# Sums of a tree-structured scan move between VectorE, TensorE and GpSimd, roots turn into Newton steps, and the order of work is written anew

## The chip, the cores and the metric

One Trainium2 chip, all 8 of its cores, each with its own share of the work and no traffic between them. The metric is the device time of the slowest core in microseconds (us). Everything is fp32. In the trace one fp32 multiplication of TensorE shows as two MATMUL rows (and two weight loads), so "x16" there is eight multiplications.

## What is computed

The reference is one layer over x of 4 x 1024 x 128: a normalization with shift and scale, an attention part that is a recurrence, and a mixture of experts. The part around the change, cut to what matters:

```python
r, k, v, a, b, w, g = projections of h and of h one step before      # 16 heads of 8
def step(S, ins):                                                     # S: 8 x 8 for each head
    Sa = einsum('bhvk,bhk->bhv', S, a_t)
    S = S * exp(w_t) + Sa[..., None] * b_t + v_t[..., None] * k_t
    return S, einsum('bhvk,bhk->bhv', S, r_t)
o = scan(step, 0, ...)
normed = (gm - mu) * rsqrt(var + 6.4e-4)                              # by head
x = x + ga * ((normed * gn_w + gn_b) * g @ W_o + b_o)
h = layernorm(x) * (1 + cb) + sb
out = shared expert(h) + sum over 8 experts, top 2 weights            # 128 -> 512 -> 128, silu
```

## The kernel before

Each core takes one half (512 steps) of one batch row. The state has to be carried from step 0, so a core computes the recurrence for 8 tiles of 128 steps: tiles 0 to 3 give only the state, tiles 4 to 7 (the own tiles) give output. A core of the first half masks the state after tile 3.

**The scan of a tile.** A tile is cut into 16 chunks of 8 steps. Within the chunks a tree of three levels joins neighbours of 1, 2 and 4 steps for all chunks at once. At each level `pool_q{l}` on GpSimd (L945, L946) multiplies Q and K vectors with B, `pe_sq{l}` on TensorE adds over the 8 channels of a head with a block matrix of ones, `dve_rank{l}` on VectorE (L1161, L1165) multiplies the scores with vectors into the tile `terms_kq`, `pool_dkq{l}` (L998) adds the decayed term, and `dve_kq{l}` on VectorE (L1193) sums the 2, 3 or 5 terms of each number into the new Q and K. The next level needs them. Own tiles have the same chain for the outputs: `pool_p{l}` (L958, L959), `pe_sp{l}`, `dve_rankp{l}` (L1172), `dve_scores{l}` (L1186), `pool_dp{l}` (L1009), `dve_p{l}` (L1199). All orders of elements of the K/Q products are given by `products`, `over_s`, `over_o` and `terms_by_sum`; `KQ_LATE = 0` makes every tile use the order "by sum, then group, then place" over numbers that lie packed by pair.

After the tree SyncE (`sp_send`) spreads K and Q to `ops` by 8 DMAs. Then the transition matrix of each chunk is made: products into `m_terms` (`dve_m`, L1212, for tiles 0 to 4, `pool_m`, L1025, for tiles 5 to 7; `pool_diag`, L1016, adds the diagonal as a ninth term) and their sum over nine terms on VectorE (`dve_mr`, L1218). `sp_send_m` spreads the matrices to `moves` by 8 more DMAs. The input of each chunk is made from v and K products (`pool_u`, L1033), summed by eight multiplications with the identity on TensorE (`pe_u`, into `ps_u`) and copied by ScalarE (`act_u`, L832). With both at hand VectorE walks the chunks: `dve_move` (L1232) and `dve_add` (L1239), 16 pairs a tile, 128 in all, one after the other. For own tiles `dve_copy`, `pool_s` (L1042) and `dve_o` (L1253) give the output in two halves.

**Behind the scan** of an own tile: `pe_center`, `act_center`, `pe_var`, `dve_var`, `dve_ginv` (a reciprocal, L1260), `act_gn` (a square root on ScalarE, L843), `pe_gn`, `dve_gn`, `dve_gate`, `pe_wo`, then the second normalization (`dve_x2` to `dve_inv2`, `act_ln2`, a square root, L847, `dve_ln2`), `act_h2`, the router (`dve_rt_...`), and nine experts: `pe_hidden` (4 multiplications), `act_silu` (4, L877), `pe_down` (4), `dve_expert` (L1350, L1353, L1356), then the store.

**The order.** Each engine works through its own list in order. The dict `PLAN` gives each step of each engine a due time; `steps(engine)` sorts by it, and the sorted list alone is what counts: the numbers make no engine wait. Waits are semaphores (`wait_ge`). `pe_warm0` and the 63 `pe_warm` multiply zeros (`nothing`) into `ps_u`; they fill TensorE's queue at chosen places and wait only for `u_ready`. The experts rotate through three PSUM banks, and two of these are the tree's: the first expert (`n_ == 0`) waits for the last projections, the third (`n_ == 2`) for `rank_p2` and `gv2` of all own tiles, the last of which is tile 7. `gv2` is signalled by `dve_scores2`.

```python
                if step == "pe_hidden":
                    n_ = own(t) * (EXPERTS + 1) + part
                    if n_ == 2:
                        pe.wait_ge(ev("rank_p2"), OWN)
                        pe.wait_ge(ev("gv2"), OWN)
```

All functions that the diff touches are nested in `build`; L562 is the one line through which all multiplications go, so they are told apart by their tiles.

Of the kernel before, what the change touches and what calls it, by code (L numbers as in the profile page):

```python
# [9 lines left out]
HEADS, K = 16, 8  # L10
# [45 lines left out]

PLAN = {
    "act_center": [116.33, 133.54, 151.9, 170.67],
    "act_cond": [3.12],
    "act_dec": [13.5, 20.38, 25.41, 31.61, 36.23, 43.13, 50.49, 72.57],  # L60
    "act_g": [34.87, 44.81, 47.97, 55.45],
    "act_gate": [36.52, 45.15, 48.53, 55.79],
    "act_gates": [14.25],
    "act_gn": [118.16, 136.2, 154.87, 173.32],
    "act_gnc": [116.51, 133.36, 151.72, 170.49],
    "act_h1": [10.34, 16.35, 21.42, 25.99, 31.23, 39.37, 45.93, 51.18],
    "act_h2": [123.75, 143.8, 162.53, 182.1],
    "act_k": [12.86, 19.74, 24.55, 30.27, 35.55, 49.16, 54.14, 72.39],
    "act_ln1": [7.49, 16.09],
    "act_ln2": [122.15, 141.27, 159.93, 179.58],  # L70
    "act_mix": [7.65, 8.69, 8.98, 10.03, 10.73, 11.01, 11.3],
    "act_norm": [16.17, 23.09, 28.81, 33.2, 41.06, 58.4, 62.84, 74.65],
    "act_qb": [13.79, 19.46, 25.7, 30.75, 35.95, 50.8, 56.32, 72.09],
    "act_r": [33.41, 44.45, 48.35, 66.83],
    "act_rt_copy": [131.31, 150.38, 169.66, 201.47],
    "act_rt_logit": [127.38, 146.36, 165.54, 185.11],
    "act_rt_relu": [124.67, 145.34, 164.09, 183.67],
    "act_rt_tanh1": [128.61, 147.61, 166.17, 185.74],
    "act_rt_tanh2": [130.2, 149.5, 168.4, 189.03],
    "act_silu": [126.24, 127.47, 128.71, 132.22, 133.76, 137.69, 138.85, 142.66, 144.2, 146.47, 148.36, 150.58, 152.42, 156.35, 157.51, 161.32,  # L80
        162.93, 164.4, 166.27, 168.5, 170.88, 174.81, 175.97, 177.15, 180.96, 182.51, 183.97, 185.88, 187.9, 189.67, 191.45, 193.2, 195, 196.75,
        198.55, 200.31],
    "act_sq": [13.22, 19.92, 24.75, 30.47, 35.25, 42.85, 50.21, 70.3],
    "act_u": [39.07, 53.67, 60.36, 75.62, 91.38, 103.35, 116.03, 145.65],
    "act_v": [14.07, 20.2, 25.24, 27.32, 35.05, 44.63, 48.15, 55.25],
    "act_w": [13.04, 19.28, 25.06, 31.05, 35.75, 42.65, 50.01, 71.89],
    "act_xn": [7.93, 8.31, 9.26, 9.65, 16.73, 17.12, 20.66, 21.04],
    "dve_add": [44.27, 44.77, 45.55, 46.46, 47.34, 47.84, 48.42, 48.99, 51.69, 52.19, 53.57, 54.38, 56.15, 57.93, 59.14, 60.05, 61.09, 61.76, 62.37,
# [1323 lines left out]
```

## Time and profile before

| | us |
|---|---|
| median of 3 runs (lowest, highest) | 222.39 (222.21, 222.65) |
| the profiled execution, its own time | 221.5 |
| its span on the slowest core (core 6); all cores | 219.8; 217.3 to 219.8 |
| busy in the span: TensorE, VectorE, ScalarE, GpSimd | 183.8, 155.2, 116.7, 108.1 |
| mean granted clock of TensorE, core 6; all cores | 0.946; 0.938 to 0.961 |

How to read it: times are from the start of the span. An engine counts as busy while an instruction of it runs; loading weights (PEld) runs beside TensorE's multiplications (PE). DVE is VectorE, ACT ScalarE, POOL GpSimd, SP SyncE. The granted clock is the share of 2.4 GHz; 0.5 is the lower of its two levels.

### The profile page before, as it was taken

What the parts mean: (1) busy time and instruction counts of PE and PEld (TensorE: products, weight loads), DVE (VectorE), ACT (ScalarE), POOL (GpSimd) and SP (SyncE); (2) the same over time, 40 slices, a digit from 0 to 9 for tenths busy, and PEclk for the clock granted to TensorE, in tenths of its full rate; (3) what the DMA queues carried; (4) which work ended last, traced back from release to release, by engine and by line L of the source; (5) the groups of instructions that cost most, each with busy time, mean ns of one, the idle gap of its engine ahead of it and who ended that gap; (6) DMA issues with size and microseconds to landing.
All of it is one profiled execution on the core that took longest, in us unless ns stands there. A gap on an engine that the chain in (4) does not pass through costs nothing. (4 is left out here: it accounts for less than half of the span.)

```text
span 219.8 us, 4570 instructions; the slowest of 8 cores (217.3 to 219.8 us)
## 1 busy us (share of the span) xinstructions
PE 183.8 (84%) x1294; PEld 163.0 (74%) x1294; DVE 155.2 (71%) x629; ACT 116.7 (53%) x317; POOL 108.1 (49%) x217
## 2 busy tenths in 40 slices
PE   1998999799956887866378298999999899999994
PEld 1997787678854676655168196799989899989993
DVE  7335454989778989898988969999899653415212
ACT  5588989474251070000000104689959978996662
POOL 6013777999698999989699323371101100000000
PEclk9999999999978996999857859999999999999999
DMA  5889424157437463156373241506000000000000
GB/s 115 235 362 305 151 71 125 36 137 205 128 89 190 111 166 83 42 164 178 88 205 107 55 136 49 147 23 170 4 12 0 3 0 12 6 0 12 3 0 12
DMA packets 21816, 21.62 MB, mean 98 GB/s; under 512 B 2720, under 2 KB 21152, under 8 KB 21536
## 3 DMA queue, kind: packets, MB, share of 16 engines
q1 hardware_dynamic: 21504, 21.21, 34.8%
q8 instruction: 10, 0.16, 0.3%
q10 hardware_dynamic: 288, 0.13, 0.3%
q14 instruction: 14, 0.11, 0.2%
HBM read 6.39 MB, written 0.26 MB: 30 GB/s over the span
## 5 line engine op out<-in xcount | busy, mean ns | idle before, releaser
L877 ACT ACTIVATE late<-bank,vec 128x128 f32<-128x128 f32 x144 | 40.7, 374 | 8.1 <-PE bank L562 7.7
L562 PE MATMUL bank<-mul,ones_hd 128*128 128x128 f32 (+2 forms) x72 | 28.0, 480 | 13.6 <-POOL mul L946 8.1
L562 PE MATMUL bank<-late,w 128*128 128x128 f32 x288 | 37.8, 279 | 1.8 <-DVE x_tok L1353 1.7
L562 PE MATMUL bank<-w,late 128*128 128x128 f32 x288 | 37.7, 279 | 0.4 <-ACT late L877 0.2
L562 PEld LDWEIGHTS bank<-late,w 128*128 128x128 f32 x288 | 34.4, 192 | 3.0 <-DVE x_tok L1353 1.7
L562 PEld LDWEIGHTS bank<-w,late 128*128 128x128 f32 x288 | 34.5, 192 | 1.2 <-ACT late L877 0.7
L562 PE MATMUL bank<-nothing 128*128 128x128 f32 x162 | 28.4, 335 | 4.5 <-DVE nothing L1081 4.5
L562 PEld LDWEIGHTS bank<-nothing 128*128 128x128 f32 x162 | 27.4, 251 | 5.9 <-DVE nothing L1081 4.5
L1239 DVE TENSOR_REDUCE bank<-terms 128x8 f32<-128x72 f32 x128 | 29.4, 230 | 1.6
L832 ACT ACTIVATE terms<-bank 128x128 f32<-128x128 f32 x8 | 3.2, 403 | 49.8 <-DVE bank L1239 45.4
L1232 DVE TENSOR_TENSOR terms<-bank,moves 128x64 f32<-128x64 f32 x128 | 27.8, 217 | 1.6
L562 PEld LDWEIGHTS bank<-mul,ones_hd 128*128 128x128 f32 x72 | 11.9, 207 | 20.2 <-POOL mul L946 13.0
L1042 POOL TENSOR_TENSOR o_terms<-state_own,moves 128x512 f32<-128x512 f32 x8 | 8.6, 1080 | 30.0 <-DVE state_own L1246 30.0
L1353 DVE SCALAR_TENSOR_TENSOR x_tok<-bank,rt_w,x_tok 128x128 f32<-128x128 f32 x28 | 9.8, 349 | 18.4 <-PE bank L562 18.2
L1033 POOL TENSOR_TENSOR u_terms<-v,ops 128x1024 f32<-128x1024 f32 x8 | 19.0, 2372 | 3.0 <-issue 2.0
L562 PE MATMUL bank<-u_terms,ident 128*128 128x128 f32 x128 | 17.3, 292 | 3.1 <-POOL u_terms L1033 3.0
L562 PE MATMUL bank<-h,w_prev 128*128 128x128 f32 x96 | 19.1, 280 | 0.8 <-DVE o_terms L1148 0.4
L562 PEld LDWEIGHTS bank<-u_terms,ident 128*128 128x128 f32 x128 | 16.1, 205 | 3.8 <-POOL u_terms L1033 3.7
L562 PE MATMUL bank<-h,w_cur 128*128 128x128 f32 x96 | 18.6, 275 | 0.0
L1165 DVE TENSOR_TENSOR terms_kq<-bank,send 128x128 f32<-128x128 f32 (+1 forms) x32 | 14.2, 477 | 5.7 <-PE bank L562 5.7
L562 PEld LDWEIGHTS bank<-h,w_prev 128*128 128x128 f32 x96 | 14.6, 192 | 1.9 <-issue 1.1
L945 POOL TENSOR_TENSOR mul<-send 128x64 f32<-128x64 f32 (+2 forms) x24 | 12.8, 532 | 5.1 <-DVE send L1193 2.9
(173 smaller groups left out, 336.9 us busy)
## 6 DMA issues: line engine op xcount, KB each, us to landing
ops<-send SPq DMA_DIRECT2D x64, 128.0 KB, 2.5
w<-in_w SPq DMA_DIRECT2D x2, 2304.0 KB, 13.3
moves<-send SPq DMA_DIRECT2D x32, 128.0 KB, 2.4
moves<-send SPq DMA_DIRECT2D x32, 64.0 KB, 2.1
x_tok<-in_x SPq DMA_DIRECT2D x2, 256.0 KB, 4.8
late<-in_w SPq DMA_DIRECT2D x2, 256.0 KB, 5.3
late<-in_wmod SPq DMA_DIRECT2D x1, 256.0 KB, 5.6
out<-x_tok SPq DMA_DIRECT2D x4, 64.0 KB, 1.6
```

Source lines behind the costliest of these rows:

```text
L562: return pe.matmul(out, lhs_t, rhs, start=start, stop=stop)
L832: act.activation(terms[t % 2][:, :, :, K], ps_u.rearrange("p (c k) -> p c k", k=K), ACT.Copy).then_inc(ev("u_ready"), 1)
L877: act.activation(hid[n_ % 2][:, m, :], ps_ffn[n_ % 3][:, m * N:(m + 1) * N], ACT.Silu, bias=vec[:, BE1 + part * HB + m:BE1 + part * HB + m ...
L945: pool.tensor_tensor(products(mul[l][:, 0, 0, :], t, l), over_s(q_r, l), over_o(b_l, l), ALU.mult).then_inc(ev(f"mul_q{l}"), 1)
L1033: pool.tensor_tensor(u_terms[:, :, :].rearrange("p l (c k) -> p c k l", k=K), vals, keys, ALU.mult).then_inc(ev("u_mul"), 1)
L1042: pool.tensor_tensor(to, state, pulled, ALU.mult).then_inc(ev("s_terms"), 1)
L1165: dve.tensor_tensor(to, products(score[:, part], t, l), over_o(by, l), ALU.mult).then_inc(ev(f"rank_kq{l}"), 1)
L1232: dve.tensor_tensor(terms[t % 2][:, part, :, 0:K], state, by, ALU.mult).then_inc(ev("moved"), 1)
L1239: dve.tensor_reduce(slot(n_ + 1), terms[t % 2][:, part, :, :], AX.X, ALU.add).then_inc(ev("state_ready"), 1)
L1353: dve.scalar_tensor_tensor(out=to, in0=y, scalar=rt_w[t % 2][:, part:part + 1], in1=to, op0=ALU.mult, op1=ALU.add).then_inc(ev("y_acc"), 1)
```

## The change

1. **K and Q sums of tiles 3 to 6** go from VectorE (`dve_kq`) to TensorE (`pe_kq{l}`: 2, 3 and 5 multiplications with the identity) and a copy on ScalarE (`act_kq{l}`). For these tiles the terms lie packed by sum. For tiles 0, 1, 2 and 7 the sums stay on VectorE, and the products are computed in the order by pair, as those of the P chain are.
2. **Transition sums of tiles 2 to 6** go from `dve_mr` to TensorE (`pe_ms`, nine multiplications into `ps_m`, the next 128 columns of `ps_u`'s bank) and a copy on ScalarE (`act_m`). For tiles 5 and 6 the products are laid out source by source, packed for each of the nine; for tiles 2 to 4 they stay nine to a number, and TensorE reads every ninth.
3. **v K sums of tiles 5 to 7** go from TensorE and ScalarE to GpSimd: `pool_ua`, three additions that fold eight terms to four, two and one (128x512, 128x256, 128x128), the last one into `terms`.
4. **Roots of tiles 5 to 7**: reciprocal and square root are replaced by a first guess from the bits and Newton steps on VectorE, 11 instructions on 128x16 (`dve_groot`) and 8 on 128x1 (`dve_lroot`). `act_gn` becomes a copy, `act_ln2` goes. Tile 4 keeps its square roots.
5. **The order**: all due times are new, and with them the order on every engine. The 63 `pe_warm` are gone; `pe_warm0` stays. Tile 7's projections and tree now stand later against the other tiles' steps. The two first experts and their down projections stand ahead of `pe_sp2` of tile 7.

The diff, cut to its core:

```diff
+U_LATE = 5
+KQ_PE = (3, 4, 5, 6)
+M_PE = (2, 3, 4, 5, 6)
+ROOT_LATE = PRE + 1
+ROOT_BITS = 1597463007.0
+GN_STEPS = [12 if t >= ROOT_LATE else 2 for t in range(PRE, TILES)]
+LN2_STEPS = [12 if t >= ROOT_LATE else 5 for t in range(PRE, TILES)]
...
+        ps_m = bank[1][:, N:2 * N]
...
+        def terms_of_moves(t):
+            if t in M_PE and t >= M_LATE:
+                return m_terms[:, :, :].rearrange("p n l -> p (n l)").rearrange("p (l n) -> p n l", n=N)
+            return m_terms[:, :, :]
...
-            if t < KQ_LATE:
+            if t in KQ_PE:
                 return ap.rearrange("p (s g o) -> p s g o", s=2 ** l, o=2 ** l)
-            return ap.rearrange("p (g o s) -> p s g o", o=2 ** l, s=2 ** l)
+            return pairs(ap, l)
...
+                if step == "pe_ms":
+                    m_multiplied(pe, t)
+                    pe.wait_ge(ev("m_diag"), t + 1)
+                    bank_read()
+                    for i in range(L + 1):
+                        last = mm(ps_m, ident[:, :], terms_of_moves(t)[:, :, i], start=i == 0, stop=i == L)
+                    last.then_inc(ev("m_sum"), 1)
...
                     if step == f"act_kq{l}":
-                        act.wait_ge(ev(f"kq_sum{l}"), t + 1)
+                        act.wait_ge(ev(f"kq_sum{l}"), KQ_PE.index(t) + 1)
+                        wait(act, f"mul_p{l}", 2 * (own(t) + 1))
+                        if l > 0:
+                            wait(act, f"rank_p{l - 1}", own(t) + 1)
...
+                if step == "act_m":
+                    act.wait_ge(ev("m_sum"), M_PE.index(t) + 1)
+                    act.activation(region(t, M0), ps_m, ACT.Copy).then_inc(ev("m_ready"), 1)
...
+                if step == "pool_ua":
+                    n_ = t - U_LATE
+                    if part == 0:
+                        pool.wait_ge(ev("u_mul"), t + 1)
+                        pool.tensor_tensor(u_terms[:, 0:4, :], u_terms[:, 0:4, :], u_terms[:, 4:8, :], ALU.add).then_inc(ev("u_fold"), 1)
+                    if part == 1:
+                        pool.tensor_tensor(u_terms[:, 0:2, :], u_terms[:, 0:2, :], u_terms[:, 2:4, :], ALU.add).then_inc(ev("u_fold"), 1)
+                    if part == 2:
+                        pool.tensor_tensor(terms[t % 2][:, :, :, K], left, right, ALU.add).then_inc(ev("u_ready_late"), 1)
...
+            def root_seed(y, x):
+                return dve.tensor_scalar(y.bitcast(I32), x.bitcast(I32), -0.5, ROOT_BITS, ALU.mult, ALU.add)
...
+                if step == "dve_groot":
+                    x, half, y, t1 = gn_var[:, m, :], gn_half[:, m, :], gn_inv[:, m, :], gn_tmp[:, m, :]
+                    if part == 0:
+                        root_seed(y, x).then_inc(ev("gn_step"), 1)
+                    elif part == 1:
+                        dve.tensor_scalar(half, x, -0.5, None, ALU.mult).then_inc(ev("gn_step"), 1)
+                    elif part % 3 == 2:
+                        dve.tensor_tensor(t1, y, half, ALU.mult).then_inc(ev("gn_step"), 1)
+                    elif part % 3 == 0:
+                        dve.tensor_tensor(t1, t1, y, ALU.mult).then_inc(ev("gn_step"), 1)
+                    else:
+                        dve.scalar_tensor_tensor(out=y, in0=t1, scalar=1.5, in1=y, op0=ALU.add, op1=ALU.mult).then_inc(ev("gn_step"), 1)
```

## Rows read from the trace of the kernel before

**Rows 1.** Windows, busy us (x instructions), PEclk, DMA; last: TensorE's zeros

```profile
47.50:137.40 89.90, 67.39 (x376) 54.49 (x375) 78.55 (x308) 17.52 (x46) 71.15 (x133) 0.87 0.48 126
137.40:216.80 79.40, 76.76 (x642) 73.32 (x641) 48.40 (x223) 62.95 (x191) 10.05 (x7) 1.00 0.10 27
...
47.50:137.40 89.90, 18.67 (x102) 18.04 (x102) 0.00 (x0) 0.87 0.48 126
```

**Rows 2.** Timeline (start, us, engine, line, operation): first state step, `dve_scores2` of tile 7, experts

```profile
47.54 0.22 DVE L1232 TENSOR_TENSOR terms<-bank,moves 128x64 f32<-128x64 f32 x1
...
136.71 0.41 DVE L1186 TENSOR_TENSOR o_terms<-bank,v 128x256 f32<-128x256 f32 x1
...
136.46 2.03 PE L562 MATMUL bank<-late,w 128*128 128x128 f32 x16
```

**Rows 3.** Groups by form, VectorE: busy us, mean ns, idle before

```profile
L1218 DVE TENSOR_REDUCE send<-m_terms 128x128 f32<-128x1152 f32 x8 | 10.7, 1343 | 0.0
...
L1165 DVE TENSOR_TENSOR terms_kq<-bank,send 128x256 f32<-128x256 f32 x16 | 9.3, 627 | 1.9 <-PE bank L562 1.9
L1193 DVE TENSOR_REDUCE send<-terms_kq 128x128 f32<-128x640 f32 x8 | 6.5, 809 | 0.0
...
L1193 DVE TENSOR_REDUCE send<-terms_kq 128x128 f32<-128x384 f32 x8 | 4.4, 552 | 0.5 <-POOL mul L959 0.4
L1193 DVE TENSOR_REDUCE send<-terms_kq 128x128 f32<-128x256 f32 x8 | 3.3, 412 | 0.0
...
L1172 DVE TENSOR_TENSOR terms_p<-bank,send 128x256 f32<-128x256 f32 x4 | 1.7, 414 | 0.0
```

**Rows 4.** Groups by form, GpSimd

```profile
L1033 POOL TENSOR_TENSOR u_terms<-v,ops 128x1024 f32<-128x1024 f32 x8 | 19.0, 2372 | 3.0 <-issue 2.0 <-DMA ops<-send 1.0
L1042 POOL TENSOR_TENSOR o_terms<-state_own,moves 128x512 f32<-128x512 f32 x8 | 8.6, 1080 | 30.0 <-DVE state_own L1246 30.0
...
L1025 POOL TENSOR_TENSOR m_terms<-send,ops 128x1024 f32<-128x1024 f32 x3 | 7.0, 2348 | 0.0
...
L945 POOL TENSOR_TENSOR mul<-send 128x256 f32<-128x256 f32 x8 | 5.9, 733 | 1.4 <-DVE send L1193 1.4
...
L958 POOL TENSOR_TENSOR mul<-send 128x256 f32<-128x256 f32 x4 | 2.6, 640 | 0.0
...
L958 POOL TENSOR_TENSOR mul<-send 128x128 f32<-128x128 f32 x4 | 1.8, 454 | 0.0
```

**Rows 5.** Timeline of GpSimd: `pool_dp2` of tile 7, idle time in brackets

```profile
130.64 0.31 POOL L1009 TENSOR_TENSOR terms_p<-send,lam 128x64 f32<-128x64 f32 x1 [6.74 <-issue]
```

**Rows 6.** Timeline: one u sum on TensorE, one copy on ScalarE

```profile
101.70 2.05 PE L562 MATMUL bank<-u_terms,ident 128*128 128x128 f32 x16 [0.53 <-POOL u_terms L1033]
...
157.48 0.40 ACT L832 ACTIVATE terms<-bank 128x128 f32<-128x128 f32 x1
```

**Rows 7.** Groups by form, ScalarE, from 137.4 to 216.8 us

```profile
L877 ACT ACT_TABLE_LOAD x6 | 7.7, 1283 | 0.1
L843 ACT ACT_TABLE_LOAD x3 | 3.8, 1283 | 0.1
L847 ACT ACT_TABLE_LOAD x3 | 3.8, 1283 | 0.1
```

**Rows 8.** Timeline of VectorE: two dependent small steps of tile 5's router

```profile
160.85 0.15 DVE L1325 TENSOR_REDUCE rt_sum<-rt_inv 128x1 f32<-128x8 f32 x1
...
161.12 0.14 DVE L1329 TENSOR_SCALAR rt_tot<-rt_sum 128x1 f32<-128x1 f32 x1
```

**Rows 9.** Timeline: the last `dve_o` and `pe_center` of tile 7

```profile
172.71 1.22 DVE L1253 TENSOR_REDUCE o<-o_terms 128x64 f32<-128x1024 f32 x1 [0.38 <-POOL o_terms L1042]
...
183.36 0.39 PE L562 MATMUL bank<-o,center 128*128 128x128 f32 x2
```

**Rows 10.** Windows of TensorE alone: busy us, PEclk, DMA share, GB/s

```profile
125.00:130.00 5.00, 4.37 (x18) 0.51 0.75 203
130.00:135.00 5.00, 4.13 (x20) 0.81 0.01 2
```

More of the change, by code:

```diff
@@ L73 @@
[L73 to L82, printed above, removed]
@@ new lines @@
+    "dve_scores2": [65.61, 83.41, 103.17, 120.84],
+    "dve_start": [0.6],
+    "dve_stat": [5.83, 6.04, 6.32, 6.52, 12.54, 12.74, 13.14, 13.34],
+    "dve_stat2": [107.07, 129.28, 147.69, 166.89],
+    "dve_var": [103.63, 121.83, 142.2, 161.45],
+    "dve_var2": [107.66, 130.29, 148.7, 167.4],
+    "dve_x2": [106.73, 128.95, 147.37, 166.57],
+    "dve_zero": [0.66],
+    "pe_center": [102.14, 120.07, 140.7, 159.95],
+    "pe_down": [115.74, 116.86, 124.52, 125.4, 128.73, 129.62, 132.29, 133.4, 136.66, 137.77, 139.79, 142.94, 143.83, 147.23, 148.12, 150.78, 151.89,
+        155.02, 156.13, 157.91, 160.17, 162.19, 165.08, 166.44, 169.1, 170.21, 173.34, 174.45, 176.23, 178.92, 179.81, 182.47, 183.36, 186.02,
+        186.91, 188.37],
@@ new lines @@
+    "pe_kq1": [44.77, 60.07, 67.64, 86.55],
+    "pe_kq2": [51.13, 66.04, 74.63, 96.41],
+    "pe_late": [12.69, 17.35, 23.25, 28.46, 34.56, 42.92, 48.87, 92.29],
+    "pe_mod": [9.24],
+    "pe_ms": [52.7, 68.35, 78.21, 89.08, 108.64],
+    "pe_norm": [17.13, 23.03, 28.24, 33.86, 38.73, 48.64, 67.15, 93.88],
+    "pe_r": [50.66, 52.24, 73.86, 97.52],
+    "pe_rt_hidden": [111.59, 134.28, 152.78, 171.1],
+    "pe_rt_logit": [112.42, 135.55, 154.8, 173.12],
+    "pe_rt_turn": [118.82, 139.56, 158.82, 187.82],
[6 rows of a table added]
@@ new lines @@
+    "pe_ss": [14.33, 19.65, 25.53, 30.47, 35.95, 44.3, 60.78, 91.85],
+    "pe_turn": [9.7, 14.06, 20.12, 24.77, 30.94, 39, 45.48, 65.34],
+    "pe_turn2": [110.64, 133.17, 151.67, 169.99],
+    "pe_u": [36.71, 45.96, 61.71, 75.76, 84.65],
+    "pe_var": [103.05, 120.98, 141.83, 161.08],
+    "pe_warm0": [3.42],
+    "pe_wo": [106.05, 128.29, 146.79, 166],
[3 rows of a table added]
+    "pool_diag": [15.88, 40.21, 48.43, 57.72, 73.02, 83.56, 104.26, 114.65],
[9 rows of a table added]
+    "pool_m": [85.42, 106.22, 130.3],
+    "pool_ones": [3.6],
@@ L243 @@
          "pe_hidden": EXPERTS + 1, "act_silu": EXPERTS + 1, "pe_down": EXPERTS + 1, "dve_expert": EXPERTS + 1}
-FROM_FIRST = ["dve_bcopy", "dve_m"] + [f"{e}_kq{l}" for e in ("pe", "act") for l in range(LEVELS)]
+TILES_OF = {"pe_ms": M_PE, "act_m": M_PE, "dve_mr": [t for t in range(TILES) if t not in M_PE]}
+TILES_OF.update({f"{e}_kq{l}": KQ_PE for e in ("pe", "act") for l in range(LEVELS)})
+TILES_OF.update({f"dve_kq{l}": [t for t in range(TILES) if t not in KQ_PE] for l in range(LEVELS)})
+FIRST = {"dve_bcopy": 0, "dve_m": 0, "pe_u": 0, "act_u": 0, "dve_ginv": PRE, "dve_inv2": PRE, "act_ln2": PRE}
@@ L254, in steps @@
             parts = PARTS.get(name, 1)
-            first = 0 if name in FROM_FIRST else TILES - len(when) // parts
-            found += [(at, name, first + i // parts, i % parts) for i, at in enumerate(when)]
+            first = FIRST.get(name, TILES - len(when) // parts)
+            tiles = TILES_OF.get(name, range(first, TILES))
+            found += [(at, name, tiles[i // parts], i % parts) for i, at in enumerate(when)]
     return [step[1:] for step in sorted(found)]
 def build(nc, x_d, w_d, vec_d, cond_d, wmod_d, bo_d, wr1_d, wr2_d, w1_d, w2_d, be2_d, out_d):
-    F32, U32 = mybir.dt.float32, mybir.dt.uint32
+    F32, U32, I32 = mybir.dt.float32, mybir.dt.uint32, mybir.dt.int32
     ALU, ACT, AX = mybir.AluOpType, mybir.ActivationFunctionType, mybir.AxisListType
@@ L571, in project, with bank_read @@
                 return last
-            summed = 0
+            summed, moved = 0, 0
+            def bank_read():
+                wait(pe, "u_ready", summed)
+                wait(pe, "m_ready", moved)
             for step, t, part in steps("pe"):
@@ L670, in _ @@
                     pe.wait_ge(ev("u_mul"), t + 1)
-                    wait(pe, "u_ready", t)
+                    bank_read()
                     for i in range(L):
@@ L1033, in _ @@
                     pool.tensor_tensor(u_terms[:, :, :].rearrange("p l (c k) -> p c k l", k=K), vals, keys, ALU.mult).then_inc(ev("u_mul"), 1)
+                if step == "pool_ua":
[4 more added lines that the diff above has]
+                    if part == 1:
+                        pool.wait_ge(ev("u_fold"), 2 * n_ + 1)
+                        pool.tensor_tensor(u_terms[:, 0:2, :], u_terms[:, 0:2, :], u_terms[:, 2:4, :], ALU.add).then_inc(ev("u_fold"), 1)
+                    if part == 2:
+                        pool.wait_ge(ev("u_fold"), 2 * n_ + 2)
+                        wait(pool, "state_ready", (t - 1) * C)
+                        left, right = [u_terms[:, i, :].rearrange("p (c k) -> p c k", k=K) for i in range(2)]
+                        pool.tensor_tensor(terms[t % 2][:, :, :, K], left, right, ALU.add).then_inc(ev("u_ready_late"), 1)
                 if step == "pool_s":
```

314 lines of the change are left out of this document (174 added, 140 removed), and 98 rows, old and new, of the table PLAN.

## The prediction

> **What bounds the kernel now.** I read the stages first, then the queues, then single waits. The windows cut the span (219.8 us) at the start of the third expert of the first own tile. After the cut, for 79.40 us, TensorE is busy 76.76 us at granted clock 1.00 [rows 1]: it bounds this stretch. Ahead of the cut it does not: 67.39 of 89.90 us, of which 18.67 us are multiplications of zeros [rows 1], while VectorE is busy 78.55 us and GpSimd 71.15 us. The third expert stands behind tile 7's scan tree, because its PSUM bank is the tree's: the row of 136.46 us holds the second and third expert, the third from about 137.4, and the tree's `dve_scores2` ends at 137.1 [rows 2]. So the end is the time T of tile 7's tree, plus TensorE's queue behind it, R = 79.4 us, plus 3.0 us of tail (the last expert accumulation, two steps and the store), which no edit touches.
>
> The profiled execution took 221.5 us around a span of 219.8; the median of the runs is 222.39, so I add differences to 222.39.
>
> **VectorE up to T.** From its first state step (47.54) to `dve_scores2` it issues 305 instructions in 89.6 us, busy 87% of it [rows 1, 2]. Two kinds of sum leave it: twelve K/Q sums (tiles 3 to 6: 4 x (0.41 + 0.55 + 0.81) = 7.1 us) and five transition sums (5 x 1.34 = 6.7 us) [rows 3]: 13.8 us. But the new order puts other work ahead of the same point: 16 state steps (16 x 0.22 = 3.5 [rows 2]), one `dve_o` (1.2 [rows 9]), a copy (0.2), two expert accumulations (0.7) and tile 4's router (16 small ones at 0.14 to 0.2 [rows 8], 2.9), less one `dve_p2` (0.4, as a reduction half as wide as the 0.81 row): 8.1 us. For tiles 0, 1, 2, 7 the rank products change from the order by sum, 0.627 us for 128x256, to the order by pair, which the P products have now, 0.414 [rows 3]: 8 x 0.213 = 1.7 us less. Net 7.4 us less, in elapsed time between 6.8 (305 rows add up to 97.2 us in 89.6) and, if the idle time shrinks in proportion to 78.55 busy, 8.5.
>
> **GpSimd up to T.** Its queue grows: the folds of tile 5 (a 128x512 addition like the 1.08 row, a 256 like the 0.64 to 0.73 rows, a 128 like the 0.45 row: 2.3 us), the first fold of tile 6 (1.1) and two `pool_s` (2.2) come ahead of tile 7's last products, two small ones (0.7) go behind. The Q products of four tiles take the pair order, 0.733 to 0.640 us for 128x256 and by the same share some 0.06 for the half-size ones: 8 x 0.15 = 1.2 less [rows 4]. Sum +3.6 us. Against it stands a hole of 6.74 us, up to 130.64, in which it waited for tile 7's P chain on VectorE, which was busy with tile 4's output and normalization [rows 5]. In the new order that chain is done long before tile 7's tree; with the hole filled, T moves by -3.1, unfilled by +3.6. VectorE says -6.8 to -8.5. The later engine decides, yet both have idle time in this stretch (11 and 19 us); I take -5, between the two queues, and keep -8.5 and +3.6 as ends.
>
> **What TensorE gets.** Ahead of T it loses 63 zero multiplications and three late u sums (24 minus the one that stood behind T, so 16), and gains 40 (K/Q) and 45 (transition) real ones. A u sum of 8 takes 2.05 us, 0.256 each, and an eviction 0.40 [rows 6]. A K/Q level then takes 2, 3 or 5 of them plus a copy on ScalarE: 0.91, 1.17 and 1.68 us, against 0.41, 0.55 and 0.81: longer by 2.0 us a tile. A transition sum takes 2.3 + 0.4 against 1.34, longer by 1.4. I cost this at nothing: GpSimd has other tiles' work queued between the levels of a tree, and ScalarE is busy only 17.5 of 89.9 us [rows 1]. If the cover is gone it costs up to 8.0 us for the K/Q levels. Its added waits (`pe_kq`, `pe_ms` behind VectorE and GpSimd) can hold `pe_front` and `pe_u` of the next tiles.
>
> **The layout of the late products** (tiles 5 and 6, GpSimd writes at a step of 128 elements): the u products are written so now, 2.372 us, the transition products packed, 2.348 [rows 4]. So 0.02 us each: nothing, from 0 to 0.1. For tiles 2 to 4 the sums on TensorE read at a step of nine elements; no row of TensorE reads so. From below 0 extra; from above I take the time of a multiplication again, 27 x 0.256 = 6.9 us. I take 0, as in the nearest rows, the u sums [rows 6], which read packed: the multiplication is of the same size. The Trainium skill (SBUF — State Buffer, Door 1: The DMA port swizzle) says that SBUF is read in 16-byte lines and that each access that crosses to a new line pays; by it the 36-byte step would pay in every column, and the sum would be up to 6.9 us longer. No row here shows it or speaks against it.
>
> **R.** Counted in both orders, TensorE has 320 multiplications from the third expert on, and 301 after the change: the u sum of tile 7 (8), two down projections (8), a turn, `pe_center` and `pe_var` of tile 5 are gone or ahead. 79.4 x 19/320 = -4.7 us. The four table loads per tile around the two square roots go for tiles 5 to 7: 12 x 1.283 = 15.4 us of ScalarE [rows 7]. But TensorE is idle only 2.6 us in the whole stretch (79.40 less 76.76 [rows 1]). I take -1.5, for a queue that is better filled, between 0 and -2.6. The roots themselves: 19 small steps per tile on VectorE at 0.15 to 0.17 us, 57 in all less 6 removed, 9 us on an engine that is busy 48.4 of 79.4. In the router such dependent steps start 0.27 us apart (160.85, 161.12 [rows 8]), so the two chains of 11 and 8 take 3.0 and 2.2 us where reciprocal, load and root took 1.8 and 1.7: 1.7 us later per tile. TensorE has experts of the former tile there: nothing, at most 1.7 x 3 if it stalls. The last state: `dve_o` of tile 7 ends at 173.9, `pe_center` of tile 7 runs at 183.4 [rows 9]: 9.4 us of slack, of which the earlier T takes 5 and shorter R about 3. So it just holds; it is what is late next.
>
> **The clock.** The granted clock was 0.51 from 125 to 130, with TensorE busy 4.37 of 5 us, and 0.81 over the next five [rows 10]: the lower level (1.2 GHz) for some 5 + 5 x 0.19 / 0.5 = 6.9 us, and full in the experts [rows 1]. Ten zero multiplications ran from 126 to 135; they are gone. If the lower level stands when the third expert starts, and as long, 6.9 us at half rate cost 3.5 us. Ahead of it stand tile 7's sums and two whole experts. I take 1, from 0 to 3.5.
>
> **Sum.** -5 - 4.7 - 1.5 + 1 = -10.2: 212.2 us.
>
> **Rivals.**
> - Full gain. T moves with VectorE's busy share, -8.5, TensorE's idle time goes, -2.6, the clock is up: -15.8, 206.6 us. For it: VectorE is the busiest ahead of T. Against: GpSimd's longer queue. 0.17.
> - GpSimd bounds. Its hole stays open and its queue is 3.6 longer: T +3.6, so 222.4 + 3.6 - 4.7 - 1.5 + 1 = 220.8 us. For it: 71.15 us busy, and the hole is a wait in its order, not a lack of work [rows 1, 5]. Against: in the new order P's chain is early. 0.12.
> - Cold TensorE. No filling, the clock low at the cut (3.5 instead of 1) and T 2 us later, as tile 7's sums run at half rate: 216.7 us. For it: [rows 10]. Against: TensorE now has 85 real multiplications where it had 63 of zeros. 0.12.
> - The nine-element step costs its upper bound on the path, +6.9: 219.1 us. 0.04.
> - Slower. Each K/Q level now goes VectorE, TensorE, ScalarE, GpSimd, and GpSimd, in order, stands still for it: four tiles x 2.0 = 8.0, its hole open, 3.6: T +11.6, 222.4 + 11.6 - 4.7 - 1.5 + 1 = 228.8 us. It decides from T + 5.2 on. Its place is `pool_q1`, `pool_q2`, `pool_b1` and `pool_dkq1` of tiles 3 to 6. Against: other tiles' products stand between. 0.06.
>
> The forecast has 0.47; 0.02 is left for no difference. The range reaches from the full gain to the cold and stepped cases, 206.5 to 219; it leaves out about 0.2 (GpSimd, slower, half of the fastest case beyond the edge). About 0.2%, 0.4 us, is what a measurement of this kernel can tell from no change. Faster 0.92, same 0.02, slower 0.06.
>
> **What would show it.** Right: `dve_scores2` of tile 7 ends near 132, the third expert starts there, TensorE is busy over 96% from there for 72 to 76 us; twelve sums on VectorE are gone and GpSimd's hole is under 2 us; no table load after the first own tile; a transition sum near 2.3 us for tiles 2 to 4 and for 5 and 6 alike. Wrong: GpSimd waits for ScalarE's copies in tiles 3 to 6; the granted clock is 0.5 behind the third expert's start; TensorE waits for `dve_o` of tile 7; a transition sum of tiles 2 to 4 takes over 3 us where that of tile 5 takes 2.3; T after 137.

## The result and the profile after

The change makes the kernel faster: 213.26 us (median of 4 runs, 212.44 to 214.78) against 222.30 us for the kernel before on the same chip, a ratio of 0.960 [0.954, 0.966]. The forecast was 212.2 us, with 206.5 to 219.0 as its range. The times below are medians of executions in which no die ran slowed down; on the chip of the last four experiments (e11, e12, e13, e9) most were slowed, so their lines give only the one or two others, without an interval, and e12 has no undisturbed trace.

The profiled execution took 214.78 us, the longest of the four, with a span of 213.0. First its spans by core, since the metric is the slowest one:

```profile
core 2: 213.0 us, clock 0.944
core 3: 210.0 us, clock 0.951
...
core 6: 206.2 us, clock 0.965
```

The cores now lie 6.8 us apart, where they lay 2.5 us apart before (217.3 to 219.8). So I read the two stretches of [rows 1] on the slowest core and compare medians over the cores beside it. Windows of core 2, cut at the first state step and at the third expert; columns as in [rows 1]:

```profile
51.40:138.60 87.20, 71.78 (x404) 59.05 (x402) 73.54 (x322) 28.13 (x70) 71.04 (x133) 0.88 0.44 115
138.60:210.10 71.50, 70.12 (x602) 68.21 (x602) 48.80 (x240) 43.50 (x161) 11.36 (x9) 1.00 0.13 34
```

Behind the cut TensorE has 602 rows instead of 642 and is busy 98% at clock 1.00. Ahead of it VectorE is busy 73.5 us instead of 78.6, in a stretch that starts 4 us later. Groups by form on core 3 (a core of median span), in the stretch from its first state step to T, to be read beside [rows 3]:

```profile
L1256 DVE TENSOR_TENSOR terms_kq<-bank,send 128x256 f32<-128x256 f32 x10 | 4.0, 416 | 0.0
...
L1377 DVE SCALAR_TENSOR_TENSOR late<-late,vec,gate 128x128 f32<-128x128 f32 x1 | 2.0, 1991 | 0.0
...
L1284 DVE TENSOR_REDUCE send<-terms_kq 128x128 f32<-128x640 f32 x1 | 0.8, 810 | 0.0
```

The rank products fell from 627 to 416 ns in every tile, by sum packed or by pair alike, and of the widest sums one is left in this stretch. A row that nobody expected stands between them: one 128x128 instruction of 1,991 ns. It is taken up below.

Medians over the eight cores of one traced execution each (us), with all experiments. T is the end of tile 7's last scores or of its last rank product (`rank_p2`), whichever is later, as the third expert waits for both; before it is the scores, in the new order the rank product, 0.46 us behind them. R is the stretch from the third expert to the last down projection. The ratio is the recorded estimate from single executions with its 95% interval, and need not be the quotient of the two medians. Each is taken against runs of the kernel before on the same chip; e1 to e4, then e5 to e7 with e10, and the last four ran on three different chips.

| kernel | time, us | ratio to before | first state step | T | third expert | R |
|---|---|---|---|---|---|---|
| before | 222.30 | 1 | 47.4 | 136.6 | 136.9 | 79.4 |
| the change | 213.26 | 0.960 [0.954, 0.966] | 49.7 | 134.6 | 134.7 | 71.9 |
| e1: K/Q sums back | 215.05 | 0.965 [0.960, 0.970] | 49.7 | 137.7 | 137.8 | 71.2 |
| e2: transition sums back | 216.57 | 0.973 [0.968, 0.978] | 50.1 | 139.6 | 139.7 | 71.0 |
| e3: v K sums back | 217.48 | 0.975 [0.969, 0.981] | 49.9 | 136.4 | 136.4 | 73.3 |
| e4: roots back | 217.40 | 0.976 [0.970, 0.982] | 49.3 | 135.2 | 135.2 | 77.1 |
| e7: new order, no zeros, none of the four parts | 224.48 | 1.009 [1.006, 1.012] | 49.6 | 141.0 | 141.1 | 77.9 |
| e5: 12 early zeros | 212.40 | 0.953 [0.947, 0.959] | 49.3 | 134.3 | 134.4 | 71.3 |
| e6: packed for tiles 2 to 4 | 213.06 | 0.958 [0.952, 0.963] | 49.6 | 135.1 | 135.2 | 71.7 |
| e10: e5 and e6 | 213.19 | 0.958 [0.953, 0.964] | 48.8 | 135.1 | 135.1 | 71.2 |
| e11: GpSimd's gap filled | 213.98 (1 run) | | 49.4 | 134.4 | 134.4 | 71.8 |
| e12: e11 and e5 | 212.45 (1 run) | | | | | |
| e13: roots in the old order | 226.82, 227.26 | | 47.5 | 135.2 | 135.5 | 84.8 |
| e9: before without zeros | 228.93 (1 run) | | 47.6 | 141.0 | 144.0 | 78.4 |

### The profile page after: what moved, and what is told of

Its sections match the earlier page's. It is cut to its first block, busy times and chain, and to the rows that moved or that the text cites. A ratio compares the mean times of both kernels' runs of the same rounds, so it can differ in the third digit from the quotient of the medians.

```text
span 213.0 us, 4616 instructions; the slowest of 8 cores (206.2 to 213.0 us)
## 1 busy us (share of the span) xinstructions
PE 184.0 (86%) x1290; PEld 165.5 (78%) x1290; DVE 152.4 (72%) x663; ACT 110.5 (52%) x321; POOL 113.1 (53%) x226
## 4 chain that ended last, share of the span: by engine, by line
PE 23%; DVE 15%; issue 5%; POOL 4%; SPq 2%; DMA 1%; ACT 1%; DVEq 0%; POOLq 0%; ACTq 0%
PE bank L607 23%; SPq L597 2%; DVE bank L1333 2%; DVE o L1347 2%; DMA moves<-send 1%; DVE terms L1323 1%; DVE late L1377 1%; DVE xn L1410 1%; POOL o_terms L1130 1%; ACT late L948 1%; DVE x_tok L1475 1%; DVE ln_tmp L1402 1%; DVE send L1309 1%; POOL u_terms L1113 1%; POOL mul L1017 1%
## 5 line engine op out<-in xcount | busy, mean ns | idle before, releaser
L607 PE MATMUL bank<-mul,ones_hd 128*128 128x128 f32 (+2 forms) x72 | 26.5, 464 | 2.6 <-POOL mul L1017 1.9
L607 PE MATMUL bank<-m_terms,ident 128*128 128x128 f32 x90 | 18.3, 370 | 2.4 <-DVE m_terms L1303 2.2
L607 PE MATMUL bank<-h,w_cur 128*128 128x128 f32 x96 | 19.5, 287 | 0.0
L607 PEld LDWEIGHTS bank<-m_terms,ident 128*128 128x128 f32 x90 | 16.4, 229 | 3.8 <-DVE m_terms L1303 2.6
L607 PEld LDWEIGHTS bank<-h,w_prev 128*128 128x128 f32 x96 | 15.8, 204 | 2.8 <-ACT h L834 2.2
L1016 POOL TENSOR_TENSOR mul<-send 128x64 f32<-128x64 f32 (+2 forms) x24 | 12.1, 504 | 8.6 <-DVE send L1230 5.5
L607 PEld LDWEIGHTS bank<-h,w_cur 128*128 128x128 f32 x96 | 15.4, 202 | 0.0
L1256 DVE TENSOR_TENSOR terms_kq<-bank,send 128x128 f32<-128x128 f32 (+1 forms) x32 | 10.6, 351 | 4.6 <-PE bank L607 4.5
L607 PE MATMUL bank<-terms_kq,ident 128*128 128x128 f32 x80 | 12.6, 302 | 0.0
L890 ACT ACTIVATE send<-bank 128x128 f32<-128x128 f32 x12 | 3.4, 286 | 16.8 <-POOL mul L1030 10.7
```

What stands on the lines that cost most here:

```text
L607: return pe.matmul(out, lhs_t, rhs, start=start, stop=stop)
L890: act.activation(right_q_left_k(t, l), ps_kq(t)[:, 0:N].rearrange("p (x g o) -> p x g o", x=2, o=2 ** l), ACT.Copy)\
L1016: pool.tensor_tensor(products(mul[l][:, 0, 0, :], t, l), over_s(q_r, t, l), over_o(b_l, t, l), ALU.mult).then_inc(ev(f"mul_q{l}"), 1)
L1256: dve.tensor_tensor(rank_terms(t, l, part), products(score[:, part], t, l), over_o(by, t, l), ALU.mult).then_inc(ev(f"rank_kq{l}"), 1)
```

## The experiments

**Undoing one part each (e1 to e4), and all four (e7).** The order of the work stays the new one; the steps of the part go back to their old engine at the same places.

```diff
-KQ_PE = (3, 4, 5, 6)                   e1, e7
+KQ_PE = ()
-M_PE = (2, 3, 4, 5, 6)                 e2, e7
+M_PE = ()
-U_LATE = 5                             e3, e7
+U_LATE = 8
-ROOT_LATE = PRE + 1                    e4, e7
+ROOT_LATE = PRE + 4
```

e1: 

> The changed kernel with the K and Q sums of tiles 3 to 6 back on VectorE (twelve reductions, 7.1 us), in the order by pair for all tiles, each placed where ScalarE's copy stood; all else as changed. Theory A (the chain ahead of the third expert is VectorE's and GpSimd's, so the move bought most of the gain): tile 7's tree ends 4 to 6 us later, total 217 to 219 us. Rival B (the move bought nothing, each level only swapped 1.8 us of VectorE for longer hops through TensorE and ScalarE): within 1 us of 213.3. Either way the stretch from the third expert on stays at 71.5 us.

e2: 

> The changed kernel with the transition sums of tiles 2 to 6 back on VectorE (five reductions of 1.34 us), packed by number as before. The trace of the changed kernel shows these sums at 4.4 us for tiles 2 to 4 on TensorE (read at a step of nine) and 2.2 for tile 5 (read packed). Theory A (VectorE's time is what counts): 3 to 5 us slower, 216 to 218 us. Rival B (the slow reads hold projections and K/Q sums in TensorE's queue, which eats what VectorE gains): within 1 us of 213.3, or faster.

e3: 

> The changed kernel with the v K sums of tiles 5 to 7 back on TensorE (eight multiplications each) and ScalarE's copy. GpSimd is freed of 2.4 us a tile (1.27 + 0.73 + 0.46), TensorE gets 2.0 us a tile, tile 7's behind the third expert. Theory A (GpSimd is the later engine ahead of tile 7's tree): the tree ends 2 to 3 us earlier, TensorE's rest is 2 us longer, total 212 to 214 us. Rival B (GpSimd's queue has slack there): tree unchanged, total 215 us.

e4: 

> The changed kernel with reciprocal and square root on ScalarE for tiles 5 to 7 as before (12 table loads more, 15.4 us of ScalarE, 51 small VectorE steps fewer). Theory A (part of the 7.9 us by which TensorE's rest shrank came from the loads): the stretch from the third expert on grows from 71.5 to 73 or 74 us, total 215 to 216 us. Rival B (experts cover both kinds of root): within 0.5 us of 213.3, and the shrinkage came from the order and the 19 multiplications that are gone.

e7: 

> The order of the changed kernel with every sum and root on the engine where it was before (K/Q, transition and v K sums, square roots on ScalarE) and the products by pair. It tells the order from the moves. Theory A (the single steps back, 1.8 + 3.3 + 4.5 + 4.6 us, add up): 227 us, slower than before, so the new order is worth something only together with the moves. Rival B (the order itself carries part of the gain, and the moves overlap): 218 to 223 us.

Of the expectations, e2's theory A held (T 5.0 us later). e1 fell between its two: T 3.1 us later, and the time not clear of the change's interval. e4 went past its theory A: R grew to 77.1 us. e3 missed both ways: T did not come earlier but 1.8 us later, although GpSimd had 4.5 us less to do ahead of it (71.3 us busy from the first state step to T, then 66.8), and R grew by 1.4; why T is later there stays open. e7 is slower than before, as its theory A said.

In ratios, the undos cost 0.005, 0.013, 0.015 and 0.016, together 0.049, or 10.9 us; e7 stands 0.049 above the change. Each of these is known to some 0.006, and in that measure the four parts add up in the new order. Without them it is 0.9% slower than before. That is not the price of the order alone: e7 has no zeros either, and e9 below shows that losing them cost the old order some 6 us. The new order with the zeros was not tried. Where each part works differs. Of K/Q and transition sums all the effect is on T (3.1 and 5.0 us later when undone), and R is even 0.7 to 0.9 shorter without them. Two causes could be behind this, as an undone sum is work on VectorE again and also work that TensorE no longer has: the mean granted clock is 0.910 to 0.944 in e1 and 0.903 to 0.913 in e2, against 0.944 to 0.967 in the change. From 30 us to T (means of the cores) VectorE is busy 5.8 us longer in e1 and 6.2 in e2. Its waits for TensorE are 7.2 us in the change, 6.6 in e1 and 9.4 in e2. So e1's loss is VectorE's work, and of e2's up to 2.2 us can be TensorE's; no run separates the two there. The roots are the reverse: T moves by 0.6, R by 5.2. TensorE's waits behind the third expert show the greater part of why, here in e4 (the columns: who waits for whom, us in all, times, the longest):

```profile
PE bank L585 <- ACT late L926: 3.3, 4, 1.4
PE bank L585 <- ACT gn_wide L891: 1.4, 3, 0.8
```

and here on the same core of the change:

```profile
PE bank L607 <- DVE x_tok L1475: 1.3, 1, 1.3
PE bank L607 <- DVE terms_p L1263: 0.5, 1, 0.5
```

No wait for ScalarE is left in the list: 4.7 us of waiting for an expert's activation (`late`) and for the square root's output (`gn_wide`) are gone, and 1.3 us of waiting for an expert's sum (`x_tok`) have come. They went together with these loads of e4:

```profile
L926 ACT ACT_TABLE_LOAD x6 | 7.7, 1283 | 0.1
L891 ACT ACT_TABLE_LOAD x3 | 3.8, 1283 | 0.1
L896 ACT ACT_TABLE_LOAD x3 | 3.8, 1283 | 0.1
```

**The roots in the old order (e13).** The order of before, its zeros, its engines, rank products by pair; Newton roots for tiles 5 to 7.

```diff
-KQ_PE, M_PE, U_LATE = (3, 4, 5, 6), (2, 3, 4, 5, 6), 5
+KQ_PE, M_PE, U_LATE = (), (), 8
-PLAN = {...}                           the new due times
+PLAN = {...}                           those of before, with dve_groot and dve_lroot where dve_ginv and dve_inv2 stood
```

> The order of before, its 63 multiplications of zeros, all sums on their old engines, the rank products of every tile in the order by pair; of the change only the Newton roots of tiles 5 to 7 are in. Theory (the table loads held the experts, and putting the roots back into the change cost 5 us behind the tree): the stretch from the third expert on falls from 79.4 to 74 to 75.5 us, the tree ends 1 to 2 us earlier for the faster rank products, the ratio is 0.970 to 0.980. Rival (the roots help only with the new order, whose queue is better filled): the stretch stays above 77.5 us, the ratio is 0.985 to 0.995.

Both theories fell: R did not shrink, it grew by 5.4 us to 84.8, and the kernel became slower than before. There were no table loads behind the third expert, and TensorE's waits, with the same core of before below, are

```profile
PE bank L586 <- ACT gn_wide L894: 3.4, 3, 1.7
PE bank L586 <- DVE x_tok L1454: 3.4, 5, 1.4
```

```profile
PE bank L562 <- DVE x_tok L1353: 1.7, 5, 0.7
```

`gn_wide` is the copy behind the 11 steps of the root. Before, it is not among TensorE's waits. In the old order TensorE has 2, 3 and 3 expert steps (a hidden or a down part) between `pe_var` and `pe_gn` of tiles 5, 6 and 7, enough for a reciprocal and a square root; the new order has 5, 4 and 4. The prediction worked out that the longer chain ends 1.7 us later per tile, and took it as covered: three times 1.7 is 5.1, nearly all of the 5.4. So the roots are worth -5.2 us or +5.4 us by the order that they stand in. That the place of `pe_gn` decides it is read from these waits and counts (`gn_wide` has 3.4 of the 5.1 us more that TensorE waits); no run moved that step alone.

**The layout for TensorE (e6).** VectorE writes the transition products of tiles 2 to 4 source by source too, and TensorE reads them packed.

```diff
-            if t in M_PE and t >= M_LATE:
+            if t in M_PE:
...
-                    dve.tensor_tensor(m_terms[:, :, 0:L]..., pushed, pulled, ALU.mult)
+                    dve.tensor_tensor(terms_of_moves(t)[:, :, 0:L]..., pushed, pulled, ALU.mult)
```

> The changed kernel with the transition products of tiles 2 to 4 written source by source by VectorE too, so that TensorE reads all five sums packed. Theory A (the read at a step of nine doubles a multiplication): each sum of tiles 2 to 4 takes 2.2 instead of 4.4 us, tile 7's tree 2 to 5 us earlier, total 209 to 212 us. Rival B (VectorE pays for the write at a step of 128 elements what TensorE gains: over 2 us instead of 1.22 for the product): total within 1 us of 213.3.

The transition sums of the change on core 4, tiles 2 to 5 (timeline: start, us), then those of e6:

```profile
57.43 4.39 PE L607 MATMUL bank<-m_terms,ident 128*128 128x128 f32 x18 [0.49 <-DVE m_terms L1303]
73.78 4.31 PE L607 MATMUL bank<-m_terms,ident 128*128 128x128 f32 x18
83.87 4.36 PE L607 MATMUL bank<-m_terms,ident 128*128 128x128 f32 x18 [0.25 <-ACT terms L900]
95.25 2.17 PE L607 MATMUL bank<-m_terms,ident 128*128 128x128 f32 x18
```

```profile
56.41 2.28 PE L585 MATMUL bank<-m_terms,ident 128*128 128x128 f32 x18 [1.09 <-DVE m_terms L1281]
74.14 2.17 PE L585 MATMUL bank<-m_terms,ident 128*128 128x128 f32 x18
83.95 2.25 PE L585 MATMUL bank<-m_terms,ident 128*128 128x128 f32 x18 [0.25 <-ACT terms L878]
97.85 2.17 PE L585 MATMUL bank<-m_terms,ident 128*128 128x128 f32 x18
```

With elements nine apart a multiplication takes 0.48 us, packed 0.24, both at the full clock (1.00 on core 4 of the change from 50 to 100 us). That costs 3 x 2.2 = 6.6 us of TensorE, close to the upper bound of 6.9. By the Trainium skill (SBUF — State Buffer, Door 1: The DMA port swizzle) each access that crosses to a new 16-byte line pays. The trace agrees: at 36 bytes every column crosses, and the step costs 0.24 us a multiplication. But the time does not follow: the ratio is 0.958 [0.952, 0.963] against 0.960 [0.954, 0.966]. TensorE is even nearly full there (core 4, from 50 to 100 us: busy 47.8 us in the change, 40.8 in e6), and yet T, 134.6 and 135.1, does not follow it. Rival B holds: VectorE pays for the packed layout, in rows by form of the change and of e6:

```profile
L1303 DVE TENSOR_TENSOR m_terms<-bank,ops 128x1024 f32<-128x1024 f32 x5 | 6.1, 1223 | 2.2 <-issue 1.8 <-DMA ops<-send 0.4
```

```profile
L1281 DVE TENSOR_TENSOR m_terms<-bank,ops 128x1024 f32<-128x1024 f32 x5 | 8.2, 1648 | 3.4 <-issue 3.0 <-DMA ops<-send 0.4
```

That is 2.1 us more on VectorE, for 6.6 us less on TensorE, and the time stays.

**The zeros (e5, e10, e9).** e5 puts the first 12 of the 63 multiplications of zeros back (due before 31 us), e10 does so on top of e6, e9 takes all 63 out of the kernel before.

```diff
+    "pe_warm": [the first 12 due times of before],      e5, e10
...
-    "pe_warm": [63 due times],                          e9, in the kernel before
+    "pe_warm": [],
```

e5: 

> The changed kernel with the 12 zero multiplications that stood ahead of 31 us in the old order put back at their due times. In the changed kernel six of eight cores show the lower clock from 23 to 27 us and the first state step stands 2.5 us later (49.7 against 47.3, median of cores). Theory A (without the zeros TensorE's clock falls early and tile 0's tree is late): no lower clock before 60 us, the first state step 1 to 2 us earlier, total 211.5 to 212.5 us. Rival B (the state chain catches up later, since VectorE and GpSimd bound it): first step earlier, tree of tile 7 and total unchanged within 0.5 us.

e10: 

> The changed kernel with both the packed transition products of tiles 2 to 4 and the 12 early zero multiplications. If both causes are real and stand on the chain to tile 7's tree, their gains add: 208 to 211 us. If GpSimd's queue bounds the tree, it is no better than the better of the two alone.

e9: 

> The kernel of before without its 63 multiplications of zeros (pe_warm), which add nothing to the result. Theory (they hold the granted clock up where TensorE has little real work): the lower level shows from 23 us on and in several stretches of the scan, the tree ends 2 to 5 us later, the ratio is 1.008 to 1.025, so that in the change their loss ate a part of the gain. Rival (they only fill a queue that has room, and the 40 K/Q and 45 transition multiplications of the change are not needed to make up for them): the ratio is 0.998 to 1.004.

e9 gave more than its theory asked: 228.93 us where the runs of before on that chip took 221.52 and 223.03; T 4.4 us later, the third expert another 2.7. TensorE from 90 to 137 us on core 7 of before (busy, granted clock), of e9, and on core 3 of the change:

```profile
90.00:100.00 10.00, 7.10 (x39) 1.00 0.48 131
100.00:110.00 10.00, 5.54 (x24) 0.75 0.52 143
110.00:120.00 10.00, 7.22 (x41) 0.74 0.55 150
120.00:130.00 10.00, 6.10 (x21) 0.60 0.38 105
130.00:137.00 7.00, 6.36 (x37) 0.84 0.15 38
```

```profile
90.00:100.00 10.00, 7.07 (x27) 0.66 0.39 106
100.00:110.00 10.00, 6.77 (x22) 0.68 0.39 107
110.00:120.00 10.00, 3.51 (x9) 0.67 0.68 186
120.00:130.00 10.00, 5.85 (x22) 0.67 0.22 60
130.00:137.00 7.00, 3.54 (x11) 0.50 0.36 100
```

```profile
90.00:100.00 10.00, 9.26 (x76) 1.00 0.50 136
100.00:110.00 10.00, 5.57 (x22) 0.91 0.55 149
110.00:120.00 10.00, 7.01 (x32) 0.58 0.15 41
120.00:130.00 10.00, 7.16 (x37) 0.66 0.39 105
130.00:137.00 7.00, 5.34 (x32) 1.00 0.22 56
```

Without the zeros the old kernel meets tile 7's sums and the first experts at the lower level (1.2 GHz). The change has no zeros either, and stands at 1.00 there: in 50 to 137 us it has 72.6 us of TensorE work, all of it real, where before had 62.9 with zeros and e9 54.8. It holds 1.00 or close to it up to 110 us, but not from 110 to 130, where it has 0.58 and 0.66, no better than before or e9; there the two first experts pass. So over most of the scan the moved sums do what the zeros did. Two stretches are left: 110 to 130 us, and the start of the kernel. TensorE on cores 2 and 6 of the change:

```profile
20.00:30.00 10.00, 8.51 (x47) 0.83 0.81 255
```

```profile
20.00:30.00 10.00, 9.14 (x61) 1.00 0.75 244
```

Six cores of the change show 0.83 here and make their first state step at 49.6 to 51.4; the two at 1.00 (5 and 6) make it at 48.0 and 48.7. In e5 two cores show 0.83, and theirs are the latest two of that run as well, 50.9 and 51.2 against 48.1 to 49.7. But the link is loose in the other runs. In e6 and e11 all eight cores show 0.83 with medians of 49.6 and 49.4, and over the eight kernels with the new order and no zeros the 59 cores at 0.83 start at 49.7 in the median, the five at 1.00 at 49.3. The time of e5 is 0.7% below the change, but the intervals touch (0.947 to 0.959 and 0.954 to 0.966), and e10, which also has the zeros, shows none of it. So a gain from 12 zeros is possible and not shown. e10's sum of gains (208 to 211 us) did not come.

**What holds T (e11, e12).** On GpSimd the v K products of tile 6 are moved ahead of the first output products of tile 5; e12 has the 12 zeros as well.

```diff
-    "pool_u": [34.29, 43.5, 52.02, 65.74, 78, 87.76, 109.97, 127.97],
+    "pool_u": [34.29, 43.5, 52.02, 65.74, 78, 87.76, 108.85, 127.97],
-    "dve_o": [99.68, 100.86, 110.26, ...],
+    "dve_o": [99.68, 100.86, 112.3, ...],
```

e11: 

> Two places in the order change, nothing else: on GpSimd the v K products of tile 6 (2.35 us) stand ahead of the first output products of tile 5, which now wait 3.01 us for the chunk steps; on VectorE the first output reduction of tile 5 stands some steps later. Theory (what holds tile 7's tree after the change is GpSimd's order: it stands still behind the output products of tile 5, and the queue behind it holds tile 7's last Q products): the 3.0 us wait shrinks below 1 us, the last scores of tile 7 come 2.0 to 2.4 us earlier (from 133.7 in the median of the cores to about 131.5), the time falls by 1.5 to 2.4, to a ratio of 0.949 to 0.953. Rival (VectorE's chunk steps set the pace, the wait of GpSimd is only their shadow and opens again at the next output products): the tree moves by less than 0.7 us, the ratio stays at 0.957 to 0.962.

e12: 

> The same, and the first 12 of the 63 multiplications of zeros are back. With them alone the ratio was 0.9529 against 0.9599 of the change. If both gains stand in different places (the start of the scan, and GpSimd's queue at 119 us), they add up: 0.944 to 0.949, and this is the fastest version. If the order of GpSimd is not what holds the tree: 0.951 to 0.956, as with the zeros alone.

(The 133.7 in e11's expectation is core 0 of the change; the median is 134.6.) The two output products of tile 5 on core 4 of the change, and of e11:

```profile
119.14 1.08 POOL L1130 TENSOR_TENSOR o_terms<-state_own,moves 128x512 f32<-128x512 f32 x1 [3.01 <-DVE state_own L1340]
...
127.17 1.07 POOL L1130 TENSOR_TENSOR o_terms<-state_own,moves 128x512 f32<-128x512 f32 x1 [1.66 <-DVE state_own L1340]
```

```profile
118.91 1.08 POOL L1108 TENSOR_TENSOR o_terms<-state_own,moves 128x512 f32<-128x512 f32 x1 [0.64 <-DVE state_own L1318]
126.72 1.08 POOL L1108 TENSOR_TENSOR o_terms<-state_own,moves 128x512 f32<-128x512 f32 x1 [3.76 <-DVE state_own L1318]
```

The first wait shrank by 2.4 us, the second grew by 2.1, and the second product started only 0.45 us earlier; the median of T moved by 0.2. The theory that GpSimd's order holds T fell. GpSimd stands still because VectorE has not yet made the state: the rival holds. e12 (212.45, one run) is no better than e5 (212.40), so the gains that its expectation adds up did not show, and no version here beats the change by more than the doubt in e5.

## Why the prediction was right, and where it was off

The sum gave -10.2 us and -9.0 was measured (222.30 to 213.26), on the forecast's own case. That the total is so near is in part luck: T gave 3.0 us less than its term and R, with the clock, 2.3 us more, and the two misses nearly cancel. Of the signs that the prediction named, three came out against it: a transition sum of tiles 2 to 4 takes over 3 us, GpSimd's hole is 3.0 us and not under 2, and T stands at 134.6 instead of 132, on core 2 after 137.

**T: the step that failed.** I took -5; the median of the cores moved by -2.0 (136.6 to 134.6), and on the slowest core T came 1.4 us later (137.1 to 138.5). The term was worked out as 7.4 us less on VectorE, against GpSimd's longer queue. GpSimd was not the limit (e11, and e3, where it has less to do and T is later); VectorE's saving was mis-sized. From 30 us to T it is busy

```profile
30.00:136.90 106.90, 89.99 (x340) 0.89 0.45 121
```

before (core 7), and

```profile
30.00:134.40 104.40, 86.96 (x357) 0.92 0.45 122
```

after (core 3): 3.0 us less, not 7.4. By parts, over the same stretch (us, means of the eight cores of before and of the change; each row counts from its start to the start of the next row or its own end, whichever comes first):

| part of VectorE's work | forecast | measured |
|---|---|---|
| K/Q sums that left | -7.1 | -6.1 |
| transition sums that left | -6.7 | -6.2 |
| rank products | -1.7 | -2.1 |
| state steps, 8 pairs more | +3.5 | +5.2 |
| tile 4's router | +2.9 | +2.6 |
| tile 4's gate product | 0 | +1.6 |
| the rest | +1.7 | +2.0 |
| all | -7.4 | -3.0 |

Two things stand between. First, I priced rows by their length, and rows overlap. The sums that left free 12.3 us and not 13.8. The 16 state rows that came add 3.0 us, and the 179 that were there add 2.1 more, since fewer other rows now start before they end. The rank products were priced wrong too, both ways: a pair took 1.10 us and takes 0.76, so it saves 0.34 and not 2 x 0.21, but all eight tiles gained and not four. Nor did VectorE's idle time in this stretch shrink, as the upper end of the term assumed: it went from 16.3 to 17.7 us (waits for TensorE 10.1 to 7.2, waits for DMAs 1.4 to 3.7). Second, the new order put one step beside another that blocks it. The gate product of tile 4 took 0.34 us before (timeline of core 7):

```profile
129.47 0.34 DVE L1269 SCALAR_TENSOR_TENSOR late<-late,vec,gate 128x128 f32<-128x128 f32 x1
```

and in the change, on core 3:

```profile
112.55 2.34 POOL L1096 TENSOR_TENSOR m_terms<-send,ops 128x1024 f32<-128x1024 f32 x1 [0.32 <-DMA ops<-send]
...
113.04 1.99 DVE L1377 SCALAR_TENSOR_TENSOR late<-late,vec,gate 128x128 f32<-128x128 f32 x1
114.95 0.21 DVE L1323 TENSOR_TENSOR terms<-bank,moves 128x64 f32<-128x64 f32 x1
```

It ends at 115.03, GpSimd's product at 114.89. So it is on 87 of the 88 cores of the kernels with the new order (1.6 to 2.5 us), and on all 24 cores of those with the old one it takes 0.34; on core 7 of before no GpSimd row stands beside it. The one exception is core 5 of the change, where VectorE is first, by 0.06 us:

```profile
112.38 0.34 DVE L1377 SCALAR_TENSOR_TENSOR late<-late,vec,gate 128x128 f32<-128x128 f32 x1
112.44 2.50 POOL L1096 TENSOR_TENSOR m_terms<-send,ops 128x1024 f32<-128x1024 f32 x1 [0.54 <-DMA ops<-send]
```

Here the gate product keeps its 0.34 us, and GpSimd's takes 2.50 instead of 2.34. By the Trainium skill (SBUF — State Buffer, SBUF: two separate sides) GpSimd and a VectorE instruction with two SBUF inputs share a port pair, and the one that starts second waits for the whole of the other; the rows agree, in both directions. 1.65 us of VectorE in the middle of the state steps goes there. That T would gain as much if the gate product stood elsewhere is not shown: core 5, without the stall, took 85.0 us from its first state step to T, the seven others 83.1 to 87.1.

The later start adds to it. I left the first state step at 47.5; it came at 49.7 in the median. Tile 1's transition product and sum (1.23 and 1.34 us) now stand ahead of it, which only moves work, and the lower clock at 20 to 30 us came new on six cores, which may be a loss: 1.5 us between the medians of cores with and without it over the change and e5 (50.2 and 48.7, 16 cores), but 0.4 over all kernels with the new order and no zeros. On core 2 the start is at 51.4, 3.9 us later than on core 6 before, and from there to T it is 2.5 us faster, so T came 1.4 later. Why core 2 is later than the other five at the same clock stays open.

**R: right in mechanism, larger in size.** -4.7 for 19 fewer multiplications, -1.5 for the roots, +1 for the clock, in all -5.2; measured -7.5 (79.4 to 71.9). The split was wrong both ways. With the order and the moved sums but with table loads (e4) R is 77.1: -2.3 where the term for fewer multiplications says -4.7. The roots gave -5.2 and not -1.5. I had bounded that term by TensorE's idle time in the kernel before, 2.6 us. This bound holds only in the old order; in the new one fewer multiplications leave more time in which TensorE waits, 4.7 us of it in e4, and the roots take that away. The clock term was 0: all cores run at 1.00 from the third expert on. The lower level came ahead of it (0.58 and 0.66 from 110 to 130 us), where the prediction gave the clock no term but in its rival.

**What was costed at nothing.** K/Q and transition sums on TensorE: right, no hop shows up, and T is 3.1 and 5.0 us earlier with them. The slower-than-before rival, four tiles of longer K/Q levels, did not come: from the first state step to T GpSimd waits 8.5 us for VectorE and 0.5 for ScalarE (means of the cores). The nine-element step: the value taken was wrong (a sum of 4.4 us, not 2.3), the conclusion held, since T does not follow TensorE there (e6). The roots' longer chain: nothing in the new order, 5.4 us in the old one (e13). The layout of GpSimd's late products: 2.34 us packed by source, 2.35 before.

## What to carry to other kernels

Price an edit on the engine that bounds a stretch by the distance between the starts of its rows, not by their length, and look at what runs on the other engines beside the new place of each moved step. Where a longer chain replaces a table switch, count the work that stands in the queue ahead of the step that reads it: the same edit was worth -5 us in one order and +5 in the other. An experiment that moves work back also changes the clock of the engine that loses it; read both before calling one the cause. Multiplications of zeros can go where real work takes their place; look at the granted clock in each stretch, also the first 30 us, before taking out all of them.

## What the hardware showed unexpectedly

- A 128x128 instruction of VectorE with two SBUF inputs grew from 0.34 to 1.99 us beside a 2.34 us product of GpSimd, and ended 0.14 us after it; where it started 0.06 us ahead it kept 0.34, and GpSimd's product took 2.50. State products (`dve_move`), with one input in PSUM, kept 0.19 to 0.23 us beside GpSimd's rows.
- An fp32 multiplication that reads its 128 columns at a step of 36 bytes took 0.48 us, packed 0.24. A VectorE product of 128x1024 that writes at a step of 128 elements took about 1.9 us and not 1.22 (8.2 - 2 x 1.22 over the three of e6), while GpSimd's took 2.34 in either layout.
- The 63 multiplications of zeros were worth some 6 us to the kernel before (the median end of TensorE's work 216.4 and 222.4, in one execution each), and what the windows show beside it is the lower granted clock.
